# Second layer's attention: four PSUM banks for the scores of row maxima and two for the shifted scores, in place of three and three

### What does this kernel compute?

```python
D_MODEL, N_QUERY, N_HEAD, D_HEAD = 256, 4, 8, 8
qh = q.reshape(b, s, N_QUERY, N_HEAD, D_HEAD)
kh = k.reshape(b, s, N_HEAD, D_HEAD)
vh = v.reshape(b, s, N_HEAD, D_HEAD)
scores = jnp.einsum('bsqhd,bthd->bqhst', qh, kh) * scale
probs = jax.nn.softmax(scores, axis=-1)
a_dot = jnp.einsum('bqhst,bthd->bsqhd', probs, vh)
...
out = a_dot * (1.0 - w) + a_mem * w
```

### What does the change do?

`side` gets a fourth bank, and `st` keeps two. A `max_scores` now waits for the reduction four items back in place of three, a `key_scores` for the exponential two items back in place of three. The products of the first and last batch that used the third bank of `st` go to the fourth of `side`.

```diff
-        st = c.enter_context(nc.psum_tensor("st_l1", [P, 3, 512], F32))
-        side = c.enter_context(nc.psum_tensor("side_l1", [P, 3, 512], F32))
+        st = c.enter_context(nc.psum_tensor("st_l1", [P, 2, 512], F32))
+        side = c.enter_context(nc.psum_tensor("side_l1", [P, 4, 512], F32))
...
-                        act(pt[:, s % 2, ORDER[o], :], st[:, (g * 4 + o) % 3, :], ACT.Exp, scale=scale).then_inc(exp_done, 1)
+                        act(pt[:, s % 2, ORDER[o], :], st[:, (g * 4 + o) % 2, :], ACT.Exp, scale=scale).then_inc(exp_done, 1)
...
-                V.tensor_reduce(negmax[:, u % 2, max_col(j), s:s + 1], side[:, n % 3, :], axis=AX.X, op=ALU.max, negate=True).then_inc(items, 1)
+                V.tensor_reduce(negmax[:, u % 2, max_col(j), s:s + 1], side[:, n % 4, :], axis=AX.X, op=ALU.max, negate=True).then_inc(items, 1)
...
-                if n >= 3:
-                    wait(items, n - 2)
-                mm(side[:, n % 3, :], qs[k][r:r + RD, h, s * P:(s + 1) * P], ks[k][r:r + RD, :], start=True, stop=True).then_inc(mx_done, 1)
+                if n >= 4:
+                    wait(items, n - 3)
+                mm(side[:, n % 4, :], qs[k][r:r + RD, h, s * P:(s + 1) * P], ks[k][r:r + RD, :], start=True, stop=True).then_inc(mx_done, 1)
...
-                if n >= 3:
-                    wait(exp_done, n - 2)
-                mm(st[:, n % 3, :], ks[k][r:r + KR, s * P:(s + 1) * P], qs[k][r:r + KR, h, :], start=True, stop=True).then_inc(st_done, 1)
+                if n >= 2:
+                    wait(exp_done, n - 1)
+                mm(st[:, n % 2, :], ks[k][r:r + KR, s * P:(s + 1) * P], qs[k][r:r + KR, h, :], start=True, stop=True).then_inc(st_done, 1)
```

More of the change, by code:

```diff
@@ L1977, in first_batch @@
                 wait(vset, 1 + G)
-                act(vs[:, :, :, 0:D], st[:, 2, 0:QB * GD].rearrange("p (i g d) -> p i g d", g=G, d=D), ACT.Identity,
+                act(vs[:, :, :, 0:D], side[:, 3, 0:QB * GD].rearrange("p (i g d) -> p i g d", g=G, d=D), ACT.Identity,
                     scale=mem.wmem[:, 1:2]).then_inc(a_v, 1)
@@ L1987, in last_batch @@
                 wait(c_lps, b + 1)
-                act(ex[:, :, :], st[:, 2, 0:QB * E].rearrange("p (i e) -> p i e", e=E), ACT.Exp, scale=-1.0).then_inc(c_ex, 1)
+                act(ex[:, :, :], side[:, 3, 0:QB * E].rearrange("p (i e) -> p i e", e=E), ACT.Exp, scale=-1.0).then_inc(c_ex, 1)
                 for h in range(2):
@@ L2502, in first_batch @@
                 for i in range(QB):
-                    last = wide(st[:, 2, i * GD:(i + 1) * GD], lambda cc: hT[:, 0, cc, i * P:(i + 1) * P], lambda cc: mem.named["wvT"][:, cc, :])
+                    last = wide(side[:, 3, i * GD:(i + 1) * GD], lambda cc: hT[:, 0, cc, i * P:(i + 1) * P], lambda cc: mem.named["wvT"][:, cc, :])
                 last.then_inc(a_vps, 1)
@@ L2522, in last_batch @@
                 for i in range(QB):
-                    last = wide(st[:, 2, i * E:(i + 1) * E], lambda cc: hT[:, 1, cc, i * P:(i + 1) * P], lambda cc: mem.named["rwT"][:, cc, :])
+                    last = wide(side[:, 3, i * E:(i + 1) * E], lambda cc: hT[:, 1, cc, i * P:(i + 1) * P], lambda cc: mem.named["rwT"][:, cc, :])
                 last.then_inc(c_lps, 1)
```

### What does the profiler show before the change?

One profiled execution on the slowest core, in us unless ns is written; L12 is line 12 of the kernel. 1 busy time (PEld: TensorE's weight loads), 2 busy tenths in 40 slices (PEclk: granted clock), 3 DMA queues, 4 the chain that ended last, 5 costly groups with the idle time before them and its releaser, 6 DMA issues. The chain is left out here.

```text
span 2674.3 us, 41645 instructions
## 1 busy us (share of the span) xinstructions
PE 1981.5 (74%) x12156; PEld 982.0 (37%) x12157; DVE 1805.5 (68%) x4129; ACT 1283.4 (48%) x2820; POOL 1219.9 (46%) x1501
## 2 busy tenths in 40 slices
PE   4577887788786488888267887888888878885690
PEld 1243444444443277777112222222222222223460
DVE  3345767777768344444477988788888886875374
ACT  1244454445442155555136766666666657572130
POOL 1213556555646500000544556657575735245582
PEclk7788898998887699999569989898989889897795
DMA  4445554553228588776423232323232312133367
GB/s 107 132 138 166 186 181 160 169 165 113 91 68 239 146 256 250 236 240 214 124 84 89 73 81 79 100 66 87 63 88 62 86 30 61 54 90 104 73 98 203
DMA packets 337804, 338.00 MB, mean 126 GB/s; under 512 B 92908, under 2 KB 300899, under 8 KB 337626
## 3 DMA queue, kind: packets, MB, share of 16 engines
q1 hardware_dynamic: 282154, 223.58, 28.1%
q0 software_dynamic: 43520, 107.56, 14.4%
q10 hardware_dynamic: 11952, 4.71, 0.6%
HBM read 172.41 MB, written 178.31 MB: 131 GB/s over the span
## 5 line engine op out<-in xcount | busy, mean ns | idle before, releaser
L2038 DVE TENSOR_REDUCE negmax_l<-side_l 128x1 f32<-128x512 f32 x1024 | 672.3, 682 | 177.1 <-PE side_l L2380 170.0
L2002 ACT ACTIVATE we<-st_l 128x512 f32<-128x512 f32 x1024 | 547.4, 595 | 268.6 <-PE st_l L2392 263.6
L2380 PE MATMUL side_l<-we 48*128 48x512 bf16 x1024 | 355.2, 413 | 74.9 <-DVE negmax_l L2038 61.0
L790 DVE TENSOR_REDUCE negmax_l<-side_l 128x1 f32<-128x384 f32 (+3 forms) x512 | 241.3, 483 | 191.8 <-PE side_l L1118 187.9
L2392 PE MATMUL st_l<-we 51*128 51x512 bf16 x1024 | 345.2, 408 | 26.4 <-ACT we L2002 15.6
L749 ACT ACTIVATE wall<-st_l 128x256 f32<-128x256 f32 (+3 forms) x512 | 200.0, 435 | 247.2 <-PE st_l L1131 241.4
L2400 PE MATMUL pv_l<-we 128*32 128x512 f32 x2048 | 294.4, 649 | 1.5 <-ACT we L2002 0.4
L559 POOL DMA_INDIRECT xs_d<-hb_l,gidx x192 | 195.8, 1020 | 74.2 <-issue 56.2
L1117 PE MATMUL side_l<-wall 96*128 96x384 bf16 (+3 forms) x512 | 168.6, 332 | 82.0 <-DVE negmax_l L790 60.1
L2380 PEld LDWEIGHTS side_l<-we 48*128 48x128 bf16 x1024 | 74.0, 95 | 402.3 <-DVE negmax_l L2038 284.8
L1384 DVE COPY xT_e<-ps_x_e 128x512 f32<-128x512 f32 x128 | 82.6, 686 | 190.5 <-PE ps_x_e L1341 190.5
(11 more groups left out here) (421 smaller groups left out, 3906.9 us busy)
## 6 DMA issues: line engine op xcount, KB each, us to landing
xs_d<-zrow_l POOLq DMA_DIRECT2D x32, 1024.0 KB
xin_e<-xs_d SPq DMA_DIRECT2D x64, 512.0 KB, 5.0
ys_d<-y_e SPq DMA_DIRECT2D x64, 512.0 KB, 3.1
wall<-q_stack SPq DMA_DIRECT2D x32, 384.0 KB
we<-q_stack SPq DMA_DIRECT2D x128, 96.0 KB
acc_d<-fill_e POOLq DMA_DIRECT2D x18, 512.0 KB, 5.4
wall<-in_L_ffn_w_experts SPq DMA_DIRECT2D x8, 1024.0 KB, 9.8
wall<-in_L_ffn_w_experts SPq DMA_DIRECT2D x16, 512.0 KB, 7.4
```

The costliest lines, as they stand in the source:

```text
L790: V.tensor_reduce(negmax[:, u % 2, j, s:s + 1], side[:, n % 3, 0:(s + 1) * P], axis=AX.X, op=ALU.max, negate=True).then_inc(items, 1)
L2002: act(pt[:, s % 2, ORDER[o], :], st[:, (g * 4 + o) % 3, :], ACT.Exp, scale=scale).then_inc(exp_done, 1)
L2038: V.tensor_reduce(negmax[:, u % 2, max_col(j), s:s + 1], side[:, n % 3, :], axis=AX.X, op=ALU.max, negate=True).then_inc(items, 1)
L2380: mm(side[:, n % 3, :], qs[k][r:r + RD, h, s * P:(s + 1) * P], ks[k][r:r + RD, :], start=True, stop=True).then_inc(mx_done, 1)
```

### How fast was the old version?

| | |
|---|---|
| median of the timed runs | 2685.17 us |
| profiled execution, its own time | 2676.04 us |
| its span | 2674.3 us |
| PE (TensorE) busy | 1981.5 us, 74% |
| DVE (VectorE) busy | 1805.5 us, 68% |
| ACT (ScalarE) busy | 1283.4 us, 48% |
| POOL (GpSimd) busy | 1219.9 us, 46% |
| mean granted TensorE clock | 0.876 of full speed |

### What happened to the run time?

Run time went up by 0.83%.

The changed kernel takes 2710.08 us (median of 14 runs, 2696.11 to 2725.44) against 2685.57 us (14 runs): ratio 1.0083, 95% interval 1.0058 to 1.0107, some 22 us slower (24.5 us by the medians). In the profiled executions the span grows from 2674.3 to 2708.9 us. From the first to the last exponential of the second layer's attention it was 1374.5 to 2426.5 us; now it is 1375.8 to 2459.8 us, 1084.0 in place of 1052.0, so the loss is made there.

The account below looks back on a forecast made before the run. The prediction took VectorE, with its row-maximum reductions, to set the pace in the second layer's attention. From 2685 us it took 32 for the fourth bank and added 11 for the lost one: 2664 us, between 2620 and 2715.

Parts of the forecast that it names:

- the price of the lost bank: Score products waiting for exponentials with one bank less: 57 waits of TensorE lengthened by about 0.2 us, 11 us added.
- The gain: VectorE's idle gaps before its maximum reductions: fourth bank removes a quarter of at most 186 x 0.68 = 127 us, 32 us.
- The rival that was named: Second-layer attention: score products tied to ScalarE's round trip, 0.1 to 0.2 us more in 256 steps, about 2720 us; slower 0.29.

### Why was the prediction wrong?

The forecast was 2664 us, 2620 to 2715, with 0.52 on faster; the kernel got slower by 0.83%, to 2710.08 us, at the upper end of the range and on the other side of the kernel before. The sum took 32 us off for the fourth bank and put 11 us on for the lost one; measured, it was about 17 off and 41 on.

**The main cause: the third bank of the shifted scores was worth more than the fourth of the maxima.** With that bank taken away alone (two banks for the shifted scores, three for the maxima) the kernel was 1.47% slower, 41 us; with the fourth bank given to the maxima as well it was 0.83% slower, so that bank gives back about 17 us (6 to 28 by the intervals).

**The step that failed: the price of the lost bank.** It was put at 11 us: 57 waits of TensorE for an exponential, each longer by 0.2 us. It measured 41 us (31 to 48). The 57 were the waits that three banks had left over; with two banks there were 251, 119.5 us in place of 39.4. Reading a future wait from the present one was the mistake: a row of waits tells how often the present depth fails, not how often a smaller one would.

**What was overlooked: the place in TensorE's order.** In front of each step's value products stands a score product of the next step. With three banks it had been issued before the step's last exponential ended, and in a step without side work the value products started 0.04 us after that end. With two banks it must wait for that same exponential, so the value products come 0.38 us after it. Of the 256 steps 61 became 0.2 to 0.45 us longer, 19.3 us in sum, 16.9 of it in steps that ran at full clock before and after. With three banks left in place and only this one wait added the kernel was 1.02% slower, 28 us; there 50 steps became longer in this way, 14.8 us in sum, and TensorE's clock was lower too, so how much of the 28 us is this delay is not shown.

**The second place is around the normalisations, and there the clock falls.** While ScalarE makes four normalisations, TensorE now stops one score product earlier, and the second max product (the scores of which VectorE takes the maxima) waits behind it. With three banks and the shorter wait put only on the two score products after the value products the kernel was 0.72% slower. In the changed kernel the steps right behind the normalisations are 21.0 us longer; TensorE's half-speed time in them rose from 2.4 to 44.1 us, which is up to 20.8 us of lost work. Issuing both max products ahead of both score products did not repair the four-and-two split: 2722.47 us, against 2710.06 us for the same order with three and three.

**The gain was right in kind and too high in size.** A quarter of a bound of 127 us, 32 us, was expected of the fourth bank; it measured about 17, beside two banks of shifted scores. TensorE's waits for VectorE at the max products fell as they should, from 346.8 to 214.9 us. Fewer waits were no gain by themselves: with the bank lost alone, and still three for the maxima, they had already fallen to 276.3 us, with no fourth bank to bring it about. VectorE's idle time before its reductions, which the bank was to shorten, rose from 170.0 to 202.9 us with the bank lost alone and was 200.9 with the fourth bank as well.

**The rival that was named came close in time (2720 us) and was half right.** It said that two banks tie every score product to ScalarE's round trip and that the fourth bank stays empty. A score product does get tied to ScalarE's round trip. But the fourth bank does not stay empty: 171 of 1024 max products start before any of the other three banks has been read out. And the cost is not 0.1 to 0.2 us in each of 256 steps: it is 0.3 us in some 60 of them, with the rest largely around the normalisations, where the clock fell. That the time came so near is in part luck.

The Trainium skill, "Perfetto Trace Analysis", section "Matmuls", asks that independent matmul groups rotate through different PSUM banks so that the evacuation of one overlaps the next group's matmuls. The runs agree and show a degree of it: two banks rotate too, and with two in place of three for the shifted scores alone the kernel was 41 us slower.

What stays open: how much of the 41 us is TensorE's clock. With the bank lost alone half-speed time in the stage rose by 27.4 us, at most 13.7 us of lost work out of 37.5 us of the stage in that trace; in the changed kernel the bound is 14.8 of 32.0. How the places share the rest is open too: the same added wait, put with three banks only on the first score product of the next step, where almost nothing was expected, cost 18 us, so a general loss of lead between TensorE and ScalarE is not excluded.

### What carries over to other kernels?

When one stream's buffer is to pay for another's, don't price it by the waits that it has now. Walk the engine's fixed order with the smaller depth: which instruction gets a new wait, and what stands right behind it? A product that is only needed later, standing in front of one that the present step needs, can turn one bank less into a delay of a whole product, here 0.3 us in some 60 steps of 256. Judge by the idle time of the engine that set the pace, since the waits of another engine can fall without a gain: here they did in a kernel without the deeper buffer too. And when the clock moves between two runs, compare the steps that ran at full clock in both.

### What did the runs show of the hardware that was not expected?

The four normalisations that ScalarE makes in one go come 14 times in the second layer's attention. In the kernel after TensorE's clock fell in the 6 us from their start at 13 of the 14 places; in the kernel before, at one. TensorE's longest stop there was 1.02 to 1.62 us after and 0.67 to 1.59 us before, so the length of the stop alone does not tell the two apart. At one of the places it was 1.03 us before and 1.02 us after; the two stretches that follow it, before and after:

```profile
1795.60:1799.40 3.80, 3.80 (x29) 1.53 (x28) 2.87 (x6) 3.80 (x9) 3.00 (x5) 1.00 0.32 96
```

```profile
1815.50:1819.00 3.50, 3.50 (x18) 1.14 (x17) 1.98 (x3) 2.82 (x5) 2.87 (x6) 0.53 0.27 89
```

The granted clock is 1.00 (2.4 GHz) in the first and 0.53, nearly all at the level of 1.2 GHz, in the second. What makes the difference is not shown. And a wait added with three banks in place, on the first score product of the next step alone, came with a clock of 0.86 in a quarter of the stage where the kernel before had 0.93, and with 18 us.
